# Folded score products, the softmax head on ScalarE, new chains at both ends, and output sums on GpSimd

**Trace summary.** One profiled execution on the slowest core, in us unless ns is written; L12 is line 12 of the kernel. 1 busy time (PEld: TensorE's weight loads), 2 busy tenths in 40 slices (PEclk: granted clock), 3 DMA queues, 4 the chain that ended last, 5 costly groups with the idle time before them and its releaser, 6 DMA issues.

```text
span 541.3 us, 5702 instructions
## 1 busy us (share of the span) xinstructions
PE 487.4 (90%) x1888; PEld 336.1 (62%) x1888; DVE 395.1 (73%) x723; ACT 275.4 (51%) x413; POOL 269.5 (50%) x229
## 2 busy tenths in 40 slices
PE   0399898787899999999999999999999999976996
PEld 0265464444576767676867676777767678742775
DVE  0149999987978787878889797978896765674210
ACT  3538544675756547645655665744673236320600
POOL 1764848578765646355564737373637134300210
PEclk9999999998999999999999999999999999997999
DMA  7990003006001401040204020312000001000010
GB/s 254 411 351 2 1 0 117 1 1 232 1 0 40 157 38 41 17 178 1 79 1 183 12 78 1 118 77 77 2 39 1 39 0 40 39 39 1 39 40 39
DMA packets 9788, 37.71 MB, mean 70 GB/s; under 512 B 1568, under 2 KB 1568, under 8 KB 8736
## 3 DMA queue, kind: packets, MB, share of 16 engines
q1 hardware_dynamic: 9200, 37.36, 18.7%
q10 hardware_dynamic: 560, 0.00, 0.1%
HBM read 28.97 MB, written 8.39 MB: 69 GB/s over the span
## 4 chain that ended last, share of the span: by engine, by line
PE 82%; DVE 6%; ACT 4%; issue 3%; DMA 2%; POOL 2%; SPq 0%; DVEq 0%; ACTq 0%; POOLq 0%
PE fo_ps L316 22%; PE fo_ps L323 10%; PE vo_ps L295 6%; PE vo_ps L296 5%; PE tq_ps L268 5%; PE tq_ps L269 5%; PE tq_ps L227 5%; PE fo_ps L216 3%; PE xw_ps L288 2%; PE xw_ps L283 2%; PE xw_ps L278 2%; PE tq_ps L303 2%; PE xw_ps L289 2%; DMA prob<-in_value_table 2%; PE xw_ps L284 2%
## 5 line engine op out<-in xcount | busy, mean ns | idle before, releaser
L316 PE MATMUL fo_ps<-w_hi,xT_r 128*128 128x512 f32 x256 | 80.5, 396 | 2.7 <-ACT xT_r L565 2.2
L1179 POOL TENSOR_TENSOR prob<-left 128x512 f32<-128x512 f32 x32 | 40.0, 1271 | 84.0 <-DVE left L866 84.0
L316 PE MATMUL fo_ps<-w_lo_r,xT_r 128*128 128x512 f32 x256 | 79.0, 390 | 0.0
L323 PE MATMUL fo_ps<-w_hi,xT_r 128*128 128x512 f32 x256 | 62.5, 396 | 0.0
L316 PEld LDWEIGHTS fo_ps<-w_hi,xT_r 128*128 128x128 f32 x256 | 47.8, 188 | 14.7 <-ACT xT_r L565 2.7
L1152 POOL TENSOR_TENSOR KV<-vt 128x512 f32<-128x512 f32 x16 | 20.6, 1287 | 69.3 <-PE vo_ps L257 52.5
L316 PEld LDWEIGHTS fo_ps<-w_lo_r,xT_r 128*128 128x128 f32 x256 | 48.0, 188 | 10.1
L323 PEld LDWEIGHTS fo_ps<-w_hi,xT_r 128*128 128x128 f32 x256 | 47.4, 188 | 10.1 <-issue 0.5
L833 DVE MAX8 top<-corr 128x8 f32<-128x256 f32 x64 | 22.5, 413 | 35.0 <-ACT corr L511 34.7
L268 PE MATMUL tq_ps<-inv,QX 128*128 128x256 f32 x128 | 39.2, 388 | 4.3 <-DVE QX L825 4.3
L1162 POOL TENSOR_TENSOR KV_r<-KV,KV_r 128x1024 fp32r<-128x1024 f32 x16 | 38.0, 2373 | 7.7 <-ACT KV_r L491 7.7
(11 more groups left out here) (108 smaller groups left out, 1158.5 us busy)
## 6 DMA issues: line engine op xcount, KB each, us to landing
xr<-in_x SPq DMA_DIRECT2D x16, 512.0 KB, 3.9
vt<-in_ctx SPq DMA_DIRECT2D x8, 1024.0 KB, 6.6
out<-xr SPq DMA_DIRECT2D x16, 512.0 KB, 2.6
vl<-in_v_last SPq DMA_DIRECT2D x8, 512.0 KB, 4.4
w_lo<-in_W SPq DMA_DIRECT2D x8, 512.0 KB, 16.0
xr<-in_B SPq DMA_DIRECT2D x1, 1024.0 KB, 12.7
xhat<-in_A SPq DMA_DIRECT2D x1, 512.0 KB, 12.8
gbias<-in_A SPq DMA_DIRECT2D x1, 512.0 KB, 13.9
```

The lines of the kernel that those rows point to most:

```text
L316: mm(fo_ps[:, q, :], xT_hi[:, k, :], wt[:, k, q * HALF:(q + 1) * HALF], start=(k == 0 and wt is w_hi), stop=False)
L323: last = mm(fo_ps[:, q, :], xT_lo[:, k, :], w_hi[:, k, q * HALF:(q + 1) * HALF], start=False, stop=(k == KD - 1))
L1179: ptt(prob[:, :, f * P:(f + 1) * P], left[:, :, 0:P], left[:, :, P:L], op).then_inc(fold_step, 1)
```

**Old kernel.**

| | value |
|---|---|
| device time, median of 3 | 543.52 us |
| the profiled execution's own time | 543.15 us |
| its span | 541.3 us |
| TensorE busy (matmul) | 487.4 us, 90% |
| VectorE busy | 395.1 us, 73% |
| ScalarE busy | 275.4 us, 51% |
| GpSimd busy | 269.5 us, 50% |
| TensorE's share of the chain that ended last | 82% |
| granted TensorE clock, mean | 0.989 of full speed |

**Computes.**

```python
x = x + tanh(g_xattn) * autocorrelation(layernorm(x), ctx, ctx)
x = x + tanh(g_ffn) * ffn(layernorm(x))

# autocorrelation(q, k, v), for each feature, along the 256 rows:
corr = ifft(fft(q) * conj(fft(k))).real
w, idx = top_k(corr, 11)
w = softmax(w)
out[pos] = sum over i of w[i] * v[min(idx[i] + pos, 255)]

# ffn(x):
out = x @ W.T + b + sum over 16 experts of probs * (x @ A.T) @ B.T   # rank 16 each
```

**Patch.**

- Scores: the table of the queries is shifted so that the scores are symmetric around a middle lag: one product gives the even part and one the odd part, each for 128 lags instead of 256. ScalarE copies the even part out of PSUM, and VectorE unfolds the two (`unfold_scores`).
- Softmax head: the differences, the sum and the bias of the exponentials are made by ScalarE (`top_softmax`), by way of the activation's bias and its accumulated sum.
- The start: queries come in an array of their own (`xq`, loaded for each sequence), their rows' statistics are split between ScalarE and VectorE for the first sequence, some first steps go from GpSimd to VectorE, TensorE runs 13 products whose results nothing reads, and the order of the first stages is changed. The ring of row tiles is 3 instead of 4.
- The end: the statistics of the last sequence's layer norm are made by VectorE (`layer_stats`, `last_scales`), and the last units' order is changed.
- Sums of the output products (`product_sums`): GpSimd makes them for units 1 to 13, VectorE for units 0, 14 and 15.

The bodies of the loops over the middle units and the lists of calls of each engine change with this; the diff is cut to its core.

```diff
-RING = 4
...
+RING = 3
...
+EARLY = 13
...
+            def early_products():
+
+                pe.wait_ge(consts_ready, 2)
+                for _ in range(EARLY):
+                    mm(fo_ps[:, 0, :], WX[:, 0, 0:P], WX[:, 0, :], start=True, stop=True).then_inc(early_done, 1)
+                pe.wait_ge(early_done, EARLY)
+                pe.wait_ge(ld_tab, 16)
+
...
-                for t in range(TILES):
-                    cols = slice(t * P, (t + 1) * P)
-                    ps = tq_ps[:, t // 2, t % 2 * L:(t % 2 + 1) * L]
-                    mm(ps, QX[:, 0, cols], inv[:, SC:SC + L], start=True, stop=False)
-                    last = mm(ps, QX[:, 2, cols], inv[:, SS:SS + L], start=False, stop=True)
+                for n, (c, plane) in enumerate(((SC, 0), (SS, 2))):
+                    for t in range(TILES):
+                        cols = slice(t * P, (t + 1) * P)
+                        last = mm(tq_ps[:, n, cols], QX[:, plane, cols], inv[:, c:c + P], start=True, stop=True)
                 last.then_inc(c_full, 1)
...
             even_weights(15, wf_done, 16)
+            ffn_rest(12)
             odd_weights(15, p2e_done, 32)
+            ffn_rounded(13)
             outputs(15, x1_step, 45)
-            ffn_rounded(13)
             ffn_rest(13)
...
+            def first_sum():
+                act.wait_ge(ld_first[0], 16)
+                nc.scalar.activation(scrap[0][:, :], xq_sb[:, 0, :], ACT.Identity, scale=-1.0 / D,
+                                     accum_out=shift[0][:, 0, 0:1]).then_inc(sum_done, 1)
+
+            def first_squares():
+                act.wait_ge(sum_done, 1)
+                nc.scalar.activation(scrap[0][:, :], xq_sb[:, 0, :], ACT.Square, bias=shift[0][:, 0, 0:1],
+                                     accum_out=rstd[0][:, 0, 0:1]).then_inc(sq_done, 1)
+
...
-                nc.scalar.activation(corr[:, :, :].rearrange("p (n t) l -> p n (t l)", n=2), tq_ps[:, :, :],
-                                     ACT.Copy).then_inc(c_evac, 1)
-
-            def top_exps(u):
-                act.wait_ge(rel_done, 2 * u + 1)
-                nc.scalar.activation(top_rel[:, :, :], top_rel[:, :, :], ACT.Exp).then_inc(top_exp_done, 1)
-
-            def top_logs(u):
-                act.wait_ge(top_summed, u + 1)
+                nc.scalar.activation(corr[:, :, 0:P], tq_ps[:, 0, :].rearrange("p (t l) -> p t l", t=TILES), ACT.Copy
+                                     ).then_inc(c_evac, 1)
+
+            def top_softmax(u):
+
+                act.wait_ge(top_step, 16 * u + 12)
+                nc.scalar.activation(minus_top[:, :], top[:, :, 0], ACT.Copy, scale=-1.0).then_inc(minus_done, 1)
+                act.wait_ge(minus_done, u + 1)
+                for t in range(TILES):
+                    nc.scalar.activation(top_rel[:, t, :], top[:, t, 0:TOPK], ACT.Exp, bias=minus_top[:, t:t + 1],
+                                         accum_out=top_sum[:, t:t + 1]).then_inc(top_exp_done, 1)
+                act.wait_ge(top_exp_done, TILES * (u + 1))
                 nc.scalar.activation(top_sum[:, :], top_sum[:, :], ACT.Ln).then_inc(log_done, 1)
+                act.wait_ge(log_done, u + 1)
+                if u > 0:
+                    act.wait_ge(exp_done, TILES * u)
+                for t in range(TILES):
+                    nc.scalar.activation(exp_bias[:, t:t + 1], top_sum[:, t:t + 1], ACT.Identity, scale=-1.0,
+                                         bias=minus_top[:, t:t + 1]).then_inc(bias_done, 1)
...
+            def unfold_scores(u):
+                odd = tq_ps[:, 1, :].rearrange("p (t l) -> p t l", t=TILES)
+                dve.wait_ge(c_evac, u + 1)
+                tt(corr[:, :, P:L], corr[:, :, 0:P], odd, ALU.subtract).then_inc(corr_done, 1)
+                dve.wait_ge(corr_done, 2 * u + 1)
+                tt(corr[:, :, 0:P], corr[:, :, 0:P], odd, ALU.add).then_inc(corr_done, 1)
+
...
-            def top_differences(u):
+            def last_tops(u):
                 dve.wait_ge(top_step, 16 * u + 12)
-                tt(top_rel[:, :, :], top[:, :, 0:TOPK], top[:, :, 0:1].broadcast_to((P, TILES, TOPK)),
-                   ALU.subtract).then_inc(rel_done, 1)
-                nc.vector.memset(top[:, :, TOPK:16], GONE).then_inc(rel_done, 1)
-
-            def last_tops(u):
-                dve.wait_ge(rel_done, 2 * (u + 1))
+                nc.vector.memset(top[:, :, TOPK:16], GONE).then_inc(rest_gone, 1)
+                dve.wait_ge(rest_gone, u + 1)
                 for t in range(TILES):
                     nc.vector.match_replace(left[:, t, :], top[:, t, 8:16], left[:, t, :], GONE).then_inc(top_step, 1)
-
-            def top_sums(u):
-                dve.wait_ge(top_exp_done, u + 1)
-                nc.vector.reduce_sum(top_sum[:, :], top_rel[:, :, :], mybir.AxisListType.X).then_inc(top_summed, 1)
-
-            def exp_biases(u):
-                dve.wait_ge(log_done, u + 1)
-                stt(out=exp_bias[:, :], in0=top_sum[:, :], scalar=-1.0, in1=top[:, :, 0],
-                    op0=ALU.mult, op1=ALU.subtract).then_inc(bias_done, 1)
...
+            def layer_stats(u):
+                dve.wait_ge(x1_step, X1_STEPS * (u + 1))
+                for r in range(2):
+                    nc.vector.bn_stats(stats[:, r, u % 2, :], x_half(u)[:, r, :]).then_inc(stats_done, 1)
+
+            def last_scales():
+                b = BATCH - 1
+                dve.wait_ge(stats_done, 4)
+                for r in range(2):
+                    nc.vector.bn_aggr(mv[:, r, :], stats[:, r, :, :]).then_inc(mv_done, 1)
+                dve.wait_ge(mv_done, 2)
+                nc.vector.tensor_scalar(rstd[1][:, b, :], mv[:, :, 1], 1.0, EPS, ALU.mult, ALU.add
+                                        ).then_inc(last_step, 1)
+                nc.vector.tensor_scalar(shift[1][:, b, :], mv[:, :, 0], -1.0, 0.0, ALU.mult, ALU.add
+                                        ).then_inc(last_step, 1)
+
...
+            def first_stats():
+                dve.wait_ge(ld_first[1], 16)
+                for h in range(2):
+                    nc.vector.bn_stats(q_stats[:, h, :], xq_sb[:, 1, h * HALF:(h + 1) * HALF]).then_inc(first_step, 1)
+                dve.wait_ge(first_step, 2)
+                nc.vector.bn_aggr(q_mv[:, :], q_stats[:, :, :]).then_inc(first_step, 2)
+                dve.wait_ge(first_step, 4)
+                nc.vector.tensor_scalar(shift[0][:, 0, 1:2], q_mv[:, 0:1], -1.0, 0.0, ALU.mult, ALU.add
+                                        ).then_inc(first_step, 1)
+                nc.vector.tensor_scalar(rstd[0][:, 0, 1:2], q_mv[:, 1:2], float(D), 0.0, ALU.mult, ALU.add
+                                        ).then_inc(first_step, 1)
+
...
+            def product_sums(u):
+                pool.wait_ge(dc_done, u + 1)
+                pool.wait_ge(p2e_done, 2 * (u + 1))
+                pool.wait_ge(p2o_done, 2 * (u + 1))
+                ptt(WX[:, 0:4:2, :], WX[:, 0:4:2, :], WX[:, 1:4:2, :], ALU.add).then_inc(p2s_done, 1)
+                ptt(WX[:, 4:8:2, :], WX[:, 4:8:2, :], WX[:, 5:8:2, :], ALU.subtract).then_inc(p2s_done, 1)
+
...
+            for k in range(6, 12):
+                rest_of_values(k)
+                fold_queries(k)
+                if k % 2 == 1:
+                    query_scales((k + 1) // 2)
+                gated_bias(k - 5)
+                product_sums(k - 2)
+                fold_weights(k - 1)
+                fold_values(k + 1)
+                if k % 2 == 0:
+                    row_scales((k - 3) // 2)
```

More of the change, by code:

```diff
@@ L21 @@
 EPS = 1e-5
-RING = 4
-QC, QS, OC, OS, IDENT = range(0, 5 * P, P)
+RING = 3
+QC, QS, WC, WS, OC, OS, IDENT = range(0, 7 * P, P)
 VC, VS, VOC, VOS, ONES = range(0, 5 * P, P)
-SC, SS = 0, L
-EC, ES, OSIN, OCOS = range(2 * L, 2 * L + 4 * P, P)
-INVERSE = 2 * L + 4 * P
+SC, SS, EC, ES, OSIN, OCOS, INVERSE = range(0, 7 * P, P)
 LN_STEPS = 3
@@ L83, in build @@
         top = sb("top", [P, TILES, 16])
-        top_rel = sb("top_rel", [P, TILES, TOPK])
-        top_sum, exp_bias = (sb(n, [P, TILES]) for n in ("top_sum", "exp_bias"))
+        top_rel = sb("top_rel", [P, TILES, TOPK], BF16)
+        heads = sb("heads", [P, 3, TILES])
+        minus_top, top_sum, exp_bias = (heads[:, n, :] for n in range(3))
         xhat = sb("xhat", [P, D])
@@ L92, in build @@
         shift, rstd = ([sb(f"{n}{k}", [P, BATCH, 2]) for k in (1, 2)] for n in ("shift", "rstd"))
-        minus_half = sb("minus_half", [P, 2])
-        g_t = sb("g_t", [P, 2])
-        pr = sb("pr", [P, 2])
+        stats_mv = sb("stats_mv", [P, 28])
+        stats = stats_mv[:, 0:24].rearrange("p (r h c) -> p r h c", r=2, h=2)
+        mv = stats_mv[:, 24:28].rearrange("p (r c) -> p r c", r=2)
+        q_stats, q_mv = stats[:, 0, :, :], mv[:, 0, :]
+        pairs = sb("pairs", [P, 3, 2])
+        minus_half, g_t, pr = (pairs[:, n, :] for n in range(3))
         tq_ps, xw_ps, vo_ps, fo_ps = (ctx.enter_context(nc.psum_tensor(n, [P, 2, 512], F32))
```

(197 more changed lines are left out.)

535 lines of the change are left out of this document (206 added, 329 removed).

**Outcome.** The kernel now needs 4.2% less time.

| | before | after |
|---|---|---|
| device time, median | 543.71 us (542.92 to 544.18, 4 runs) | 520.66 us (518.80 to 522.07, 4 runs) |
| ratio, 95% interval | | 0.9575 [0.9542, 0.9609] |
| the profiled execution: time, span | 543.15, 541.3 us | 522.07, 520.3 us |
| TensorE busy | 487.4 us, 90% | 484.6 us, 93% |
| VectorE, ScalarE, GpSimd busy | 395.1, 275.4, 269.5 us | 388.6, 292.5, 312.7 us |

The change made the kernel faster by 23.05 us. Although TensorE got less to do, its busy time fell by only 2.8 us: 13.6 us of it are the new products whose results nothing reads (line 239), and some of the rest ran at a lower clock.

The account below looks back on a forecast made before the run. The prediction took TensorE's own work to bound the steady stage; 543.5 us less 20 from halved score columns and 9 from both ends and a lighter VectorE gave 514.5, say 514 us, range 502 to 529.

Parts of the forecast that it names:

- TensorE alone sets the steady time: Steady stage, 200 to 300 us: TensorE is busy for all 100.00 us, so only its own work sets the time.
- 1.7 us a unit and 20 us in all from the scores: Score products: 16 records a unit go from 3.44 to 1.74 us; 27 us over 16 units, of which 20 counted.
- 9 us together from the start, the end and a lighter VectorE: Both ends and ramp: 3 to 5 us back at each end, a little from the lighter VectorE, 9 us together.
- 3 to 5 us and a little: Start: 3 to 5 us from split statistics and queries ahead of values, plus a little in the ramp from lighter VectorE.
- VectorE and GpSimd do not set the steady time: Steady stage: VectorE about 2 us less a unit, GpSimd some 70 us more in all, with room; neither sets the time.
- "A little" from the lighter VectorE before that: Ramp: the lighter VectorE gives back a little, within the 9 us together with both ends; no size of its own.
- The slower end, PSUM held longer and sums of twice the length exposed in 13 units: Folded scores' 1.4 us PSUM hold and 2.3 us longer sums exposed: 48 us back against 27, 564 us; slower: 0.06.

**Why the prediction came out inside its range, and 7 us on the optimistic side.**

The main cause of the measured outcome is TensorE's halved score columns, as forecast. The kernel with the change, but with every score product issued twice, took 543.13 us against 543.47 of the kernel before in the same runs (ratio 0.9987, interval 0.9968 to 1.0006) and 520.66 of the changed one: that work alone carries 22.5 of the 23.05 us. The forecast of 514 us was within 7 us, and the range of 502 to 529 held. Its steps, one by one:

- **TensorE alone sets the steady time: right.** From 200 to 300 us of the changed kernel TensorE is busy for all 100 us, and when 1.79 us of score records were added to a unit, the unit grew by 1.79 us, from 26.60 to 28.39.
- **1.7 us a unit and 20 us in all from the scores: right.** Their records went from 3.44 to 1.78 us a unit, and issuing every score product twice cost 22.5 us, 16.3 of them between the first and the tenth turned tile. The 22.5 us are a net figure: the repeated products also fill idle places, and the mean granted clock was 0.984 with them and 0.968 without.
- **9 us together from the start, the end and a lighter VectorE: this step failed; about half a microsecond came of it.** It shows where the kernel before is set beside the changed one with every score product issued twice, which has the same score columns. The end gained 4.6 us (149.6 and 145.0 us from the tenth turned tile on), as forecast. The start lost 0.6 us (first turned rows at 138.55 and 139.11 us), where 3 to 5 us and a little were forecast. And the steady stage between lost 4.0 us (253.11 and 257.10), 1.2 of them by the experiment itself, where the forecast had no loss at all. So 20 us were 2.5 too few and 9 us 8.5 too many; that the two errors partly offset each other is luck.
- **Why the start gave nothing.** The first useful product starts at 17.75 us instead of 22.57. But up to the first turned rows, ahead of which both kernels issue the same useful products, TensorE was without useful work for 36.2 us before and 37.9 us after, 13.6 of them spent on products that nobody reads: what was gained at first came back as later waits. Four of these waits, of 2.2 to 4.1 us, were each followed by a fall of the granted clock to half, for 20.5 us altogether. With these places, and one of 3.2 us near the end, filled by products that nobody reads, the first turned rows came 7.1 us earlier, the end was 3.6 us shorter, and the kernel took 511.58 us. The forecast counted an idle time at its own length and no more; the 9.1 us that came back are what this left out.
- **Why the steady stage gained less than the scores.** The unit shrank by 1.4 us and not by 1.66, because the feed-forward records, which the diff does not touch, went from 227.5 to 233.1 ns on average. The change made small tensors smaller that stand ahead of the one that is loaded as weights there, and so moved its address. With 32 unused bytes ahead of it the records took 229.4 ns and the kernel 516.56 us, 4.1 less: 2.9 us by the pace, the rest, as it seems, by a clock that fell less often in that run.
- **VectorE and GpSimd do not set the steady time: right. "A little" from the lighter VectorE before that: too small.** VectorE's work fell from 24.0 to 22.5 us a unit, where about 2 us less were forecast. With the output sums back on VectorE the unit still took 26.60 us, up to 27.07 in its last steps, but the first turned rows came 6.1 us later and the kernel took 528.49 us. So moving these sums was worth 7.8 us, most of it before the steady stage, where TensorE waits for them: 8.5 us with VectorE making them all, 5.6 us with GpSimd making them from unit 1 on, although GpSimd takes 2.41 us for one and VectorE 1.22.
- **The slower end, PSUM held longer and sums of twice the length exposed in 13 units: did not happen in the steady stage,** where TensorE has no idle time at all. It happened once ahead of it: for unit 1 TensorE waited 4.1 us for GpSimd's sums, and behind that wait the clock was at half for 3.4 us.

That the parts other than the scores come to about zero together is thus no sign that they do nothing: 4.6 us gained at the end stand against the losses, and without the move of the sums the kernel would be 7.8 us slower. The single figures overlap, by the clock above all, and cannot be added up. The two repairs, the pad and the fillers, were not run in one kernel.

**What to carry to other kernels.**

Where one engine is full for a whole stretch, work taken off it shows up one for one, and work moved between the others, while they keep some room, shows up only in the stretches where the first engine waits. Take a landmark for a measure only where both kernels have issued the same work ahead of it. Price an idle time of TensorE by what its clock does behind it, too: read the granted clock by stretch, and a few products that nobody reads may be cheaper than a gap. And compare the pace of the records that the diff leaves alone: if it changes, look at what the change did to the addresses of the tensors they read.

**What the runs showed of the hardware that was not expected.**

- **A short idle time costs more than itself.** In the kernel after, behind 3.83 us without work, the granted clock was 0.50 (the lower level, 1.2 of 2.4 GHz) for 10.24 us, of which TensorE worked for 7.41; records of 512 columns that follow one another every 0.43 us otherwise took 0.86. Behind 4.08, 2.16 and 2.81 us of idle time it was 0.50 for 3.4 us each. In all, TensorE worked 25.6 us at the lower level, which is 12.8 us of lost time at most; keeping it occupied gave back 10.4 us of the span. A fall does not follow each time: behind the same 2.16 us at the same place the kernel with 32 bytes of padding kept its clock at 1.00. The Trainium skill ("TensorE: Matmul & The Clock Gate", Part 1) says that the throttled level is the default and that activity releases it; these stretches agree, and so does the start of the kernel before, where the first rounded products of 512 columns came 0.43 us apart and those from 28.4 us on 0.22 to 0.24.
- **The address of a weight tile changes the pace of the products.** 128 columns of rounded weights, 512 columns streamed: 233.1 ns a record on average with xT where the change put it (by the tensors' sizes, 32 over a multiple of 64 bytes), 229.4 ns with 32 bytes ahead of it, in kernels that differ in nothing else. The Trainium skill ("SBUF — State Buffer", Operand start alignment) asks for a multiple of the element size and says that this "is about legality, not speed", and that its runs timed nothing; both addresses fulfil it, and the difference in pace was 0.18 us for each of 16 tiles, 2.9 us of this kernel.
